# Layer-norm statistics of a coming batch made two slots sooner in a software-pipelined attention on one Trainium2 core

## The chip, the core and the metric

The kernel runs on one core of a Trainium2 chip. The core has five engines with an instruction list each: TensorE (PE in the profile, its weight loads apart as PEld), VectorE (DVE), ScalarE (ACT), GpSimd (POOL) and SyncE (SP, which here only issues transfers). They run side by side and meet through semaphores. The metric is device time in microseconds (us) from one launch, the median of several runs; lower is better.

## The reference, cut to what matters

The input is 16 batches of 256 tokens with 128 channels, and a context of 64 tokens with 64 channels for each batch. The program is two transformer layers; the second has two attentions and a mixture of experts. The change lies in the first attention of the first layer alone:

```
z = layernorm(x)                       # per token: mean and variance over 128 channels
q, k, v = z @ Wq + bq, z @ Wk + bk, z @ Wv + bv     # 16 heads of 8 channels
y = softmax(causal(q k^T / sqrt(8))) v
y = y + softmax((z @ Wcq + bcq) kc^T / sqrt(8)) vc  # kc, vc from the context
x = x + y @ Wp + bp
```

The statistics named in the title are the mean and the variance of each token, and the variance with 1e-5 added, from which GpSimd then makes the reciprocal of the standard deviation.

## The kernel before, in words

**Slots.** The first attention is written as a software pipeline of slots, ten (U = 10) to a batch of 256 tokens, which are two tiles of 128 tokens. Slot u of batch n is number 10n + u. Each engine's list is written out by a function of its own (`tensor_slot`, `vector_slot`, `scalar_slot`, `gpsimd_slot`), slot after slot, so the order on an engine is fixed when the program is built; at run time an engine only waits at semaphores. In slot u of batch n TensorE makes the scores of one unit of two (for the last two units eight) heads of that batch, ScalarE their exponentials, and GpSimd sets the masked part to zero (`gpsimd_select`, L792, on `a_prob`).

**Work for other batches.** The steps before and after the scores have their own offsets. A table such as `{0: -36, 1: -29}` says that part 0 of batch b is done in slot 10b - 36 and part 1 in slot 10b - 29; the function `batches` turns this into the parts that fall in a slot. Slot -36 is u = 4 of the batch four earlier. In the order of one batch's slots VectorE does the following.

- Slot 2: the fifth row maximum of the next batch (here called m4, L623; the eight of a batch are m0 to m7), then the output of token tile 0 of the batch before (use `e0`): a reciprocal (L661) and a product (L663).
- Slot 3: the output of token tile 1 (`e1`, L661 and L663), the output of the cross attention (`e2`, L668 and L670), and the sum of both (L673, `a_y<-a_y,a_yc`).
- Slot 4: the maximum m5 (L623), then the statistics of the batch four ahead: two BN_STATS (L151), two BN_AGGR (L155) and one TENSOR_SCALAR that adds 1e-5 (L160, `aln_tmp`).
- Slot 5: the maximum m6 over the cross scores (L618, two instructions). Slot 6: the biases of v and of the first tile's q and k (L643, L635), then m7 (L618).
- Slot 1: the normalisation of the batch three ahead (L188).

**The maxima.** Every row maximum is a product on TensorE (L510 for m4 and m5, L519 for m6 and m7, L501 for m0 to m3) into one pair of PSUM banks, which VectorE reads. TensorE writes the next only when VectorE is through with the one before:

```
        if n:
            nc.tensor.wait_ge(max_done, M * n + m)
```

In the last slots TensorE's list runs: m5 (slot 4), transposes of q (L398), scores, products with v (L535, L538), transposes of k (L404), m6 (slot 5), scores, the projections L389 and L381, m7 (slot 6).

**The ring.** Projections and outputs share a ring of two PSUM banks; TensorE waits until the use two places earlier has been read out. `e0`, `e1` and `e2` are uses of this ring that VectorE reads out; the transposes of q in slot 4 take the bank that `e1` leaves.

**GpSimd** reads `aln_tmp` in slot 10b - 34 (L171). Beside the masking it splits q and k into two float16 parts (L779, L784, L786), and in batches 1 to 11 one piece of the coming feed-forward's weights in slot 5 (L864, L866).

Of the kernel before, what the change touches and what calls it, by code (L numbers as in the profile page):

```python
# [242 lines left out]
def l0_attention(pr, mem, ffn, meanwhile):  # L243
# [81 lines left out]
    def batches(n, u, slots):  # L325

        pairs = [(part, *divmod(U * n + u - slot, U)) for part, slot in slots.items()]
        return [(part, batch) for part, batch, rest in pairs if rest == 0 and 0 <= batch < B]

    def projections(n, u):  # L330
        return batches(n, u, SLOT)
# [264 lines left out]
    def vector_normed(n, k):  # L596
        src = pr.x[:, 2 * n:2 * n + 2, :]
        if k == 0:
            nc.vector.wait_ge(pr.x_in[n // 2], 16)
            ln.vector_stats(n, src)  # L600
        else:
            if n >= 2:
                nc.vector.wait_ge(pro_full, ring.full(("z", n - 2)))
            ln.vector_normalise(n, z[n % 2], src).then_inc(z_ready, 1)

    def vector_max(n, m):
        kind, e, pair = maxima[m]
        pe, banks = slice(2 * e, 2 * e + 2), slice(max_bank(n, m), max_bank(n, m) + 2)
        nc.vector.wait_ge(max_full, M * n + m + 1)
        if m == 0 and n:  # L610
            nc.vector.wait_ge(pro_full, ring.full(("nm", n - 1)))
        if kind == "late":
            out, groups = nm[:, 1, pe, 0, 2 * pair:2 * pair + 2], 2
        elif kind == "early":
            out, groups = nm[:, 0, pe, 0, :], 4
        else:
            for t in range(2):
                inst = nc.vector.tensor_reduce(  # L618
                    nm[:, t, pe, 1, :], psum[:, banks, t * T:t * T + T].rearrange("p i (a b) -> p i a b", a=G), X,
                    ALU.max, negate=True)  # L620
            inst.then_inc(max_done, 1)
            return
        nc.vector.tensor_reduce(out, psum[:, banks, :].rearrange("p i (a b) -> p i a b", a=groups), X, ALU.max,  # L623
                                negate=True).then_inc(max_done, 1)

    def vector_projection(use):
        kind, n = use
        bank = bank_of(use)
        nc.vector.wait_ge(pro_full, ring.full(use))
        if kind in ("qk0", "qk1"):  # L630
            t = int(kind[2])
            nc.vector.wait_ge(bload, 16 * 4)
            if n:
                nc.vector.wait_ge(low, 3 * (n - 1) + t + 1)
            nc.vector.tensor_tensor(qf[t][:, :, :].rearrange("p a c -> p (a c)"), bank[:, 0:3 * C],  # L635
                                    bcat[:, 0:3, :].rearrange("p a c -> p (a c)"), ALU.add).then_inc(pro_v, 1)
        elif kind == "ck":
            if n:
                nc.vector.wait_ge(low, 3 * n)
            nc.vector.tensor_tensor(kcf[:, :], bank[0:TC, 0:C], bctx[0:TC, 0, :], ALU.add).then_inc(pro_v, 1)  # L640
        elif kind == "v":
            nc.vector.wait_ge(wrest, 16 * 7)
            nc.vector.tensor_tensor(V[n % 3][:, :, :, 0:D], bank[:, 0:T].rearrange("p (t h d) -> p t h d", t=2, d=D),  # L643
                                    bcat[:, 3, :].rearrange("p (h d) -> p h d", d=D).unsqueeze(1).to_broadcast([P, 2, H, D]),
                                    ALU.add).then_inc(pro_v, 1)
        elif kind == "cv":
            for a in range(2):
                half = slice(TC * a, TC * a + TC)
                heads = lambda m: m[half, :].rearrange("p (j i a d) -> p i a j d", j=4, a=2, d=D)
                for i in range(2):  # L650
                    inst = nc.vector.tensor_tensor(Vc[n % 3][half, i, :, a, 0:D], heads(bank[:, 0:C])[:, i, a, :, :],
                                                   heads(bctx[:, 1, :])[:, i, a, :, :], ALU.add)
            inst.then_inc(pro_v, 1)
        else:
            vector_epilogue(n, int(kind[1]), bank)
# [25 lines left out]
    def vector_slot(s):  # L681
        n, u = divmod(s, U)
        for m, batch in first_maxima(n, u):
            vector_max(batch, m)
        for use in projections(n, u):
            if DRAIN[use[0]] == "v":
                vector_projection(use)
        for m, batch in last_maxima(n, u):
            vector_max(batch, m)
        for k, batch in batches(n, u, {0: -36, 1: -29}):  # L690
            if batch:
                vector_normed(batch, k)
        if n in (B - 2, B - 1) and u in (2, 5):
            ffn.vector_normed(n - B + 2, u // 5)
# [125 lines left out]
    for slot in (tensor_slot, vector_slot, scalar_slot, gpsimd_slot):  # L820
        for s in range(U * FIRST, tail):
            slot(s)
    sync_program()
    return Tail(tail, last, tensor_slot, vector_slot, scalar_slot, gpsimd_slot, exp_done, U * B, ys_ready, 3 * B,
                av_done, NV * B, x_done)

# [2044 lines left out]
```

## Time and profile before

| what | us |
|---|---|
| median of three runs | 1407.14 |
| lowest and highest of the three | 1404.19, 1414.99 |
| the profiled execution, its own time | 1408.13 |
| its span, from the first instruction to the last | 1406.4 |
| TensorE busy in the span | 1322.3 |
| VectorE busy | 981.8 |
| ScalarE busy | 853.9 |
| GpSimd busy | 662.9 |

The mean granted clock of TensorE in this execution is 0.972 of its full speed. The first attention is the stretch from the start to about 345 us; from 63 us to 290 us it repeats batch by batch. Times in rows are counted from the start of the span. In a timeline row the first two numbers are the start and the duration, and brackets at its end give how long the engine stood idle before it and what ended that; two rows of one engine can overlap by some hundredths of a microsecond, since an instruction starts while the one before still drains.

### The profile page before, as it was taken

The page shows a single profiled execution, that of the slowest core. Times are in us where ns is not written, and L with a number is a line of the kernel's source. Part 1 is how long each engine was busy: PE and PEld are TensorE (multiplying, and loading weights), DVE is VectorE, ACT ScalarE, POOL GpSimd, SP SyncE. Part 2 cuts the span into 40 slices and gives each one's busy share as a digit, 9 for nine tenths or more (in the row PEclk, how much of TensorE's full clock was granted, in tenths as well). Part 3 has the DMA queues.
Part 4 walks back from the last instruction along what each step waited for, and adds up shares of the span by engine and source line. Part 5 has one row for each costly group of instructions (what it writes and reads, how often), then busy time and mean ns, then how long its engine had stood idle before and what let it go on. Part 6 is the DMA issues. An engine that isn't in the chain of part 4 may idle for free.

```text
span 1406.4 us, 44208 instructions
## 1 busy us (share of the span) xinstructions
PE 1322.3 (94%) x18558; PEld 864.0 (61%) x18558; DVE 981.8 (70%) x2242; ACT 853.9 (61%) x1349; POOL 662.9 (47%) x1134
## 2 busy tenths in 40 slices
PE   7999999988999998989999999998999999999895
PEld 4455555554555554466777777666767777677585
DVE  6788888875555454668888888664567887876243
ACT  3678777876665665567777777663456666532352
POOL 4455566542010002156676676453347776454265
PEclk8999999998999999999999999999989999998898
DMA  7000000000600000000010010021001111032451
GB/s 228 3 3 3 4 3 3 3 3 2 172 0 1 1 0 1 1 3 25 25 33 24 27 33 24 27 67 26 1 32 48 48 48 48 32 98 81 133 170 46
DMA packets 54742, 53.85 MB, mean 38 GB/s; under 512 B 8857, under 2 KB 48797, under 8 KB 54290
## 3 DMA queue, kind: packets, MB, share of 16 engines
q1 hardware_dynamic: 50642, 44.20, 10.2%
q0 software_dynamic: 2816, 6.11, 1.2%
q8 instruction: 148, 2.42, 0.7%
q10 hardware_dynamic: 1088, 0.72, 0.2%
q14 instruction: 48, 0.39, 0.1%
HBM read 20.34 MB, written 14.49 MB: 25 GB/s over the span
## 4 chain that ended last, share of the span: by engine, by line
PE 74%; DVE 14%; POOL 4%; ACT 3%; issue 3%; DMA 1%; SPq 1%; POOLq 0%; DVEq 0%; ACTq 0%
PE psum L1572 6%; DVE a_nm L623 5%; PE psum L1600 4%; PE psum L1234 4%; PE psum L960 4%; PE psum L961 4%; PE psum L962 4%; PE psum L1198 3%; PE psum L2623 3%; PE psum L1543 2%; PE psum L1584 2%; PE psum L2060 2%; PE psum L2598 1%; PE psum L535 1%; PE psum L2069 1%
## 5 line engine op out<-in xcount | busy, mean ns | idle before, releaser
L1655 DVE TENSOR_REDUCE b_nm<-psum 128x4 f16<-128x1024 f32 x128 | 156.6, 1223 | 52.1 <-PE psum L1577 51.4
L740 ACT ACTIVATE a_prob<-psum 128x768 f32<-128x768 f32 (+1 forms) x160 | 136.2, 853 | 53.5 <-PE psum L467 51.8
L623 DVE TENSOR_REDUCE a_nm<-psum 128x4 f16<-128x1024 f32 (+1 forms) x96 | 117.2, 1222 | 27.3 <-PE psum L480 26.2
L792 POOL TENSOR_SCALAR_AFFINE_SELECT a_prob<-a_prob 128x512 f32<-128x512 f32 x128 | 82.0, 641 | 109.0 <-ACT a_prob L740 108.8
L171 POOL TENSOR_TENSOR f_ln_rstd<-f_ln_tmp,pow_half 128x4 f32<-128x4 f32 x24 | 26.3, 1097 | 201.1 <-DVE f_ln_tmp L160 201.0
L1088 ACT ACTIVATE xo_sb<-psum,f_w_h_s 128x512 f32<-128x512 f32 x64 | 44.1, 689 | 88.2 <-PE psum L962 88.2
L1572 PE MATMUL psum<-b_QTh,b_KTh 32*128 32x256 f16 x512 | 70.4, 272 | 7.2 <-DVE b_nm L1655 5.2
L1577 PE MATMUL psum<-b_KTh,b_QTh 32*128 32x256 f16 x512 | 70.6, 273 | 0.0
L1572 PE MATMUL psum<-b_QTh,b_KTl 32*128 32x256 f16 x512 | 69.4, 268 | 0.0
L1572 PE MATMUL psum<-b_QTl,b_KTh 32*128 32x256 f16 x512 | 69.4, 267 | 0.0
L1577 PE MATMUL psum<-b_KTl,b_QTh 32*128 32x256 f16 x512 | 69.3, 268 | 0.0
L1577 PE MATMUL psum<-b_KTh,b_QTl 32*128 32x256 f16 x512 | 69.3, 268 | 0.0
L2741 POOL DMA_INDIRECT out_dram<-m_ys,m_number x40 | 42.1, 1053 | 42.7 <-DVE m_ys L2666 33.3
L1741 ACT ACTIVATE f_hT0h<-psum 128x1024 f32<-128x1024 f32 x32 | 32.8, 1024 | 45.2 <-PE psum L1584 45.2
L1029 DVE TENSOR_TENSOR f_hT1l<-xo_sb,f_hT1h 128x512 f16<-128x512 f32 x32 | 22.2, 693 | 47.6 <-ACT f_hT1h L1089 47.6
L1029 DVE TENSOR_TENSOR f_hlastl<-xo_sb,f_hlasth 128x512 f16<-128x512 f32 x32 | 22.2, 692 | 46.2 <-ACT f_hlasth L1089 46.2
L1778 POOL TENSOR_SCALAR_AFFINE_SELECT b_late<-f_hT0h 128x256 f32<-128x256 f32 x64 | 36.9, 599 | 37.1 <-ACT f_hT0h L1741 37.1
L960 PE MATMUL psum<-f_hT0h,f_h_wh 128*128 128x512 f16 x128 | 49.2, 384 | 5.3 <-DVE f_hT0l L1023 5.2
L961 PE MATMUL psum<-f_hT0l,f_h_wh 128*128 128x512 f16 x128 | 49.3, 385 | 0.0
L962 PE MATMUL psum<-f_hT0h,f_h_wl 128*128 128x512 f16 x128 | 49.2, 384 | 0.0
L1584 PE MATMUL psum<-b_nmT,b_group_row 32*128 32x256 f16 x512 | 49.0, 268 | 0.0
L960 PE MATMUL psum<-f_hT1h,f_h_wh 128*128 128x512 f16 x128 | 48.5, 379 | 0.0
(457 smaller groups left out, 4645.5 us busy)
## 6 DMA issues: line engine op xcount, KB each, us to landing
f_h_wh<-b_rden SPq DMA_DIRECT2D x64, 128.0 KB, 2.1
f_h_wh<-c_rden SPq DMA_DIRECT2D x64, 128.0 KB, 2.1
expert_in<-empty SPq DMA_DIRECT2D x8, 662.5 KB, 10.8
m_xt<-expert_in SPq DMA_DIRECT2D x7, 662.5 KB, 5.6
m_w<-in_L_ffn_w_dram SPq DMA_DIRECT2D x16, 256.0 KB, 2.5
x_sb<-in_x_dram SPq DMA_DIRECT2D x8, 256.0 KB, 4.1
f_w_h_w<-in_L_ffn_h_w_dram SPq DMA_DIRECT2D x2, 1024.0 KB, 7.6
out_dram<-m_send SPq DMA_DIRECT2D x8, 256.0 KB, 2.5
```

Of the source, the lines that this page charges most:

```text
L623: nc.vector.tensor_reduce(out, psum[:, banks, :].rearrange("p i (a b) -> p i a b", a=groups), X, ALU.max, negate=True).then_inc(max_done, 1)
L740: nc.scalar.activation(prob[unit % 5][:, :, 0:width], psum[:, first:first + 2, 0:width], ACT.Exp, scale=SCALE).then_inc(exp_done, 1)
L792: nc.gpsimd.affine_select(out=diagonal, in_=diagonal, compare_op=ALU.is_ge, fill=0.0, base=0, pattern=[[0, 4], [1, P]], channel_multiplier ...
L960: nc.tensor.matmul(bank, wh[:, k, m * P:m * P + P], xh[:, k, :], start=(k == 0), stop=False)
L961: nc.tensor.matmul(bank, wh[:, k, m * P:m * P + P], xl[:, k, :], start=False, stop=False)
L962: inst = nc.tensor.matmul(bank, wl[:, k, m * P:m * P + P], xh[:, k, :], start=False, stop=(k == K4 - 1))
L1234: inst = nc.tensor.matmul(bank[:, to], hT[n % 2][:, k, to], li3[:, k, :], start=(t == 0 and k == 0), stop=True, skip_group_check=True)
L1572: t.matmul(psum[:, first_bank + i, to], key[r, g, own], q[r, g, :], start=(k + first + second == 0), stop=False, skip_group_check=True)
L1577: inst = t.matmul(psum[:, 2 + i, to], q[r, g, own], key[r, g, :], start=(k + first + second == 0), stop=(first == 1), skip_group_check=True)
L1584: inst = t.matmul(psum[:, first_bank + i, k * T:k * T + T], self.group_row[r, g, :], self.nmT[n % 2][r, :], start=False, stop=True, skip_g ...
L1600: inst = t.matmul(self.pr.psum[D * j:D * j + D, 6, 0:T], self.group_col[:, g, :], self.prob[(unit + j // 2) % 4][:, j % 2, kb * T:kb * T + ...
L1655: v.tensor_reduce(self.nm[:, :, :].rearrange("p t (j r) -> p j t r", r=32)[:, 2 * e:2 * e + 2, :, g], self.pr.psum[:, 2:4, :].rearrange("p ...
```

## The change

One number: the statistics (part 0) move from slot 10b - 36 to slot 10b - 38, that is from u = 4 to u = 2 of the batch four earlier. In a slot they stand last, so they now follow `e0` of slot 2 and stand ahead of `e1` of slot 3. Nothing is added or removed.

```
-        for k, batch in batches(n, u, {0: -36, 1: -29}):
+        for k, batch in batches(n, u, {0: -38, 1: -29}):
             if batch:
                 vector_normed(batch, k)
```

`vector_normed(batch, 0)` is a wait for the tokens' load and the five instructions of `LayerNorm.vector_stats` (L151, L155, L160), with a wait for the engine's own results between the kinds.

VectorE, slots 2 to 5 of a batch in the regular stretch, before (each row is an instruction's line, its name, what it writes and reads, the shape; x2 stands for two):

```order
L661 RECIPROCAL a_den<-psum 128x16
L663 TENSOR_TENSOR a_y<-psum,a_den 128x128
L661 RECIPROCAL a_den<-psum 128x16
L663 TENSOR_TENSOR a_y<-psum,a_den 128x128
L668 RECIPROCAL a_denc<-psum 128x32
L670 TENSOR_TENSOR a_yc<-psum,a_denc 128x256
L673 TENSOR_TENSOR a_y<-a_y,a_yc 128x256
L623 TENSOR_REDUCE a_nm<-psum 128x2x4
L151 BN_STATS aln_stat<-x_sb 128x6 x2
L155 BN_AGGR aln_mv<-aln_stat 128x2 x2
L160 TENSOR_SCALAR aln_tmp<-aln_mv 128x2
L618 TENSOR_REDUCE a_nm<-psum 128x2x4 x2
```

The same place with the change:

```order
L661 RECIPROCAL a_den<-psum 128x16
L663 TENSOR_TENSOR a_y<-psum,a_den 128x128
L151 BN_STATS aln_stat<-x_sb 128x6 x2
L155 BN_AGGR aln_mv<-aln_stat 128x2 x2
L160 TENSOR_SCALAR aln_tmp<-aln_mv 128x2
L661 RECIPROCAL a_den<-psum 128x16
L663 TENSOR_TENSOR a_y<-psum,a_den 128x128
L668 RECIPROCAL a_denc<-psum 128x32
L670 TENSOR_TENSOR a_yc<-psum,a_denc 128x256
L673 TENSOR_TENSOR a_y<-a_y,a_yc 128x256
L623 TENSOR_REDUCE a_nm<-psum 128x2x4
L618 TENSOR_REDUCE a_nm<-psum 128x2x4 x2
```

The three rows of the statistics have passed `e1`, `e2`, their sum and m5 (the L623); m6 (the L618) now follows m5 at once. This holds for the statistics of batches 5 to 15, eleven times.

VectorE before the first scores, where there are no outputs yet (statistics of batch 3; those of batch 4 move in the same way), as one piece of the difference:

```order
 L188 TENSOR_SCALAR a_z<-x_sb,aln_mv,aln_rstd 128x128 x2
-L623 TENSOR_REDUCE a_nm<-psum 128x2x4 x2
+L623 TENSOR_REDUCE a_nm<-psum 128x2x4
 L151 BN_STATS aln_stat<-x_sb 128x6 x2
 L155 BN_AGGR aln_mv<-aln_stat 128x2 x2
 L160 TENSOR_SCALAR aln_tmp<-aln_mv 128x2
+L623 TENSOR_REDUCE a_nm<-psum 128x2x4
 L618 TENSOR_REDUCE a_nm<-psum 128x2x4 x2
```

Here the statistics pass one instruction, m5, and stand between m4 and m5. The statistics of batches 0, 1 and 2 keep their places. The lists of TensorE, ScalarE, GpSimd and SyncE are the same in both kernels.

## Rows read from the trace of the kernel before

**Rows 1.** The page, busy time of each engine and share of the span.

```profile
PE 1322.3 (94%) x18558; PEld 864.0 (61%) x18558; DVE 981.8 (70%) x2242; ACT 853.9 (61%) x1349; POOL 662.9 (47%) x1134
```

**Rows 2.** The chain of waits, batch 11: start, duration, what held the end.

```profile
250.00 0.05 issue
...
259.90 0.40 DVE aln_stat L151 x2
```

**Rows 3.** Stretch, length, busy PE, PEld, DVE, ACT, POOL, clock: batch 11, then 12.

```profile
254.47:273.63 19.16, 18.43 (x306) 10.91 (x303) 16.32 (x34) 14.93 (x23) 11.12 (x20) 1.00 0.01 3
270.16:289.07 18.91, 18.36 (x305) 10.88 (x303) 15.31 (x30) 14.93 (x23) 8.82 (x17) 1.00 0.01 3
```

**Rows 4.** Timeline of TensorE, batches 11 and 12: transposes of q, then m6, m7.

```profile
258.05 0.62 PE L398 MATMUL psum<-ident,a_tok 128*128 128x128 f16 x8
...
260.21 0.41 PE L519 MATMUL psum<-a_KcT,a_QT 32*128 32x64 f16 x16
...
262.49 0.32 PE L519 MATMUL psum<-a_KcT,a_QT 32*128 32x64 f16 x10 [0.18 <-DVE a_nm L618]
...
279.37 0.41 PE L519 MATMUL psum<-a_KcT,a_QT 32*128 32x64 f16 x16
...
281.40 0.32 PE L519 MATMUL psum<-a_KcT,a_QT 32*128 32x64 f16 x10
```

**Rows 5.** Waits, 62 to 282 us: in total, times, longest.

```profile
PE psum L519 <- DVE a_nm L618: 1.9, 11, 0.2
```

**Rows 6.** Timeline of VectorE, batch 11, slots 2 to 5.

```profile
255.96 0.29 DVE L663 TENSOR_TENSOR a_y<-psum,a_den 128x128 f32<-128x128 f32 x1
257.00 0.26 DVE L661 RECIPROCAL a_den<-psum 128x16 f32<-128x16 f32 x1 [0.75 <-PE psum L427]
257.29 0.29 DVE L663 TENSOR_TENSOR a_y<-psum,a_den 128x128 f32<-128x128 f32 x1
...
258.34 0.43 DVE L673 TENSOR_TENSOR a_y<-a_y,a_yc 128x256 f32<-128x256 f32 x1
258.68 1.22 DVE L623 TENSOR_REDUCE a_nm<-psum 128x8 f16<-128x1024 f32 x1
...
260.61 0.55 DVE L160 TENSOR_SCALAR aln_tmp<-aln_mv 128x2 f32<-128x2 f32 x1
261.06 1.28 DVE L618 TENSOR_REDUCE a_nm<-psum 128x8 f16<-128x512 f32 x2
```

**Rows 7.** Timeline of GpSimd over the same slots.

```profile
256.65 0.64 POOL L792 TENSOR_SCALAR_AFFINE_SELECT a_prob<-a_prob 128x512 f32<-128x512 f32 x1
...
257.70 0.42 POOL L786 TENSOR_TENSOR a_kctok<-a_kcf,a_kctok 64x128 f16<-64x128 f32 x1
258.60 0.66 POOL L792 TENSOR_SCALAR_AFFINE_SELECT a_prob<-a_prob 128x512 f32<-128x512 f32 x1 [0.47 <-ACT a_prob L740]
260.50 0.64 POOL L792 TENSOR_SCALAR_AFFINE_SELECT a_prob<-a_prob 128x512 f32<-128x512 f32 x1 [1.24 <-ACT a_prob L740]
261.08 0.61 POOL L864 CAST f_w_wh<-f_w_w_w 128x512 f16<-128x512 f32 x1
```

**Rows 8.** Line L160 over the program: durations in ns, lowest, median, highest.

```profile
L160 DVE TENSOR_SCALAR aln_tmp<-aln_mv x16: 168/541/546, 4.5 to 260.6; 128x2 f32<-128x2 f32 x16
```

**Rows 9.** Timelines of VectorE and GpSimd, batch 14: two meetings.

```profile
308.56 0.43 DVE L679 TENSOR_TENSOR x_sb<-x_sb,a_res 128x256 f32<-128x256 f32 x1
...
315.20 0.75 DVE L673 TENSOR_TENSOR a_y<-a_y,a_yc 128x256 f32<-128x256 f32 x1
...
308.62 0.86 POOL L792 TENSOR_SCALAR_AFFINE_SELECT a_prob<-a_prob 128x512 f32<-128x512 f32 x1 [1.12 <-ACT a_prob L740]
...
315.02 0.65 POOL L792 TENSOR_SCALAR_AFFINE_SELECT a_prob<-a_prob 128x512 f32<-128x512 f32 x1
```

**Rows 10.** Timeline of VectorE ahead of the regular stretch: m5 in each.

```profile
29.37 1.22 DVE L623 TENSOR_REDUCE a_nm<-psum 128x8 f16<-128x1024 f32 x1 [0.60 <-PE psum L480]
...
47.69 1.22 DVE L623 TENSOR_REDUCE a_nm<-psum 128x8 f16<-128x1024 f32 x1 [1.13 <-PE psum L480]
```

## The prediction

> **What bounds the kernel now.** The page comes first: TensorE is busy for 94% of the span, VectorE for 70% [rows 1]. So an edit on VectorE pays only where TensorE stands still for it. The second view is the chain of waits. In a batch of the regular stretch the statistics stand in it, right behind m5: they begin at 259.90 [rows 2], and m6 follows at 261.06 [rows 6], so the chain gives them 1.16 us a batch. That is not yet their price, since the chain only says which work came last, not by how much. The third view says that: the stretch table [rows 3]. Batch 11 makes the last statistics, batch 12 none. Their periods are 19.16 and 18.91 us at the same granted clock of 1.00, so the statistics cost **0.25 us a batch** where they stand now. The timeline of TensorE puts the loss in one place [rows 4]: from m6 to m7 it takes 262.49 - 260.21 = 2.28 us in batch 11, with a wait of 0.18 for m6's reading on VectorE, and 281.40 - 279.37 = 2.03 us in batch 12, without a wait. The waits say how often: 11 times [rows 5], once for each of the batches whose statistics the order lists show moving past the outputs. The reader is to see that VectorE's 1.16 us and TensorE's 0.25 us are the same event, and that TensorE's own 2.03 us cover the rest.
>
> **What the change removes.** With the statistics gone from between m5 and m6, VectorE is free for m6 as it is in batch 12. If nothing else moves, the 2.28 become 2.03: 11 x 0.25 = 2.75 us. The statistics of batches 3 and 4, which also move, are costed below.
>
> **What the change puts in the way.** In the new place there is an idle time: VectorE waits 0.75 us for e1 [rows 6]. The block begins when e0's product ends, at 255.96 + 0.29 = 256.25 [rows 6]. From the first BN_STATS to the start of L160 it takes 260.61 - 259.90 = 0.71 us [rows 2, 6], so L160 starts at 256.96. There it meets GpSimd's masking, which runs from 256.65 [rows 7]. The old place shows what that does: L160 takes 0.17 us alone and 0.54 to 0.55 beside a masking [rows 8], and the instruction behind it starts 261.06 - 260.50 = 0.56 us after the masking did [rows 6, 7]. So e1's reciprocal starts at 256.65 + 0.56 = 257.21 instead of 257.00, **0.21 us late**. Without the meeting it would be at 257.13 at most, 0.13 late; this is the lower end.
>
> **What the 0.21 us reach.** Everything on VectorE up to m5 shifts by it, one instruction after the other.
> - e1's product ends at 257.29 + 0.29 + 0.21 = 257.79 [rows 6]; TensorE's transposes of q, which take e1's bank, start at 258.05 [rows 4]. Covered by 0.26; with that gone, TensorE would lose there what is over it.
> - m5 ends at 258.68 + 1.22 + 0.21 = 260.11 [rows 6]. From the end of a maximum to TensorE's next product the chain shows 0.05 us [rows 2], so m6 could start at 260.16; TensorE comes to it at 260.21 [rows 4]. Covered, by 0.05 us only. From a delay of 0.26 us on, TensorE waits here for what is over it, and from 0.51 us on (0.26 + 0.25) the change loses.
> - The sum of both outputs, L673, starts at 258.34 + 0.21 = 258.55, and GpSimd's next masking at 258.60 [rows 6, 7]. Both read SBUF, and two meetings show that the earlier one holds the other up [rows 9]. At 308.56 VectorE's sum of two tiles is 0.06 us ahead of a masking: the sum takes its 0.43, the masking 0.86 instead of 0.63. At 315.20 L673 is 0.18 us behind one: it takes 0.75 instead of 0.43. Here VectorE is ahead by 0.05, so I take the first case: the masking grows to about 0.86 and ends at 259.46, over 1 us before GpSimd's next work at 260.50 [rows 7]. Nobody feels it.
> - GpSimd reads L160's result only in slot 6; it comes some 4 us sooner than before, so no wait is added.
>
> Ahead of the regular stretch m5 waits 0.60 and 1.13 us for TensorE [rows 10], and the moved block (0.71 + 0.17 = 0.88 us, or with a masking up to 1.26) fits in or pushes m5 by 0.28 at most, where the m6 behind it is not waited for either. I cost this at nothing; if that cover failed it were two times 0.3 us at most.
>
> A rule is weighed against the meeting of L160 and the masking. The row's answer is a delay of 0.21 us and a gain of 2.75 us. The Trainium skill (SBUF — State Buffer, section "Who interferes with whom") says that VectorE and GpSimd share a pair of ports as an exclusive lock, and that the one which starts first holds it "for the whole instruction". By that, L160 would start only when the masking's recorded time is over, at 257.29, and e1 0.08 us later (0.17 less the usual overlap of 0.09), at 257.37: TensorE would wait 0.37 - 0.26 = 0.11 us at m6, and the gain by the page, an estimate, would be 11 x 0.14 = 1.5 us. In the old place the row differs: the next instruction starts 0.08 us before the masking's recorded end. I go by the row.
>
> **Sum.** The gain is 2.75 us on TensorE. The profiled execution took 1408.13 us (its span 1406.4 and some 1.7 around it), so it would become 1405.4. It stands 1.0 us above the median of the three runs, 1407.14; from the median the forecast is **1404.4 us**.
>
> **The rivals.**
> - *L673 loses the race* (slower). It decides at 0.05 us. If the masking at 258.60 gets in first, m5 starts only when that masking is done. In the meeting at 315.02 L673 ended at 315.95, 0.93 us after the masking's start [rows 9]; m5 starts 0.09 before L673's end (258.34 + 0.43 against 258.68 [rows 6]), thus 0.84 after the masking's start, at 259.44. It ends at 260.66, TensorE's m6 starts at 260.71 instead of 260.21, m7 2.03 later at 262.74 against 262.49 now: 0.25 lost a batch, 2.75 us in all, **1409.9 us**. For it: the margin is smaller than the 0.06 seen. Against: 0.06 was enough. The skill's page (SBUF — State Buffer, same section) names such an instruction, with two inputs in SBUF, as one that contends with GpSimd's reads, the first to start winning; the two meetings agree.
> - *No gain*: the wait moves from m7 to m6. For a delay of about 0.5 us at e1, twice what I have, the gain is used up: **1407.1 us**. It needs L160 to be held longer than in the old place, for instance because GpSimd goes on without a pause behind this masking.
> - *GpSimd keeps L160 out until it pauses*, at 257.70 + 0.42 = 258.12 [rows 7] (slower). Then e1 starts at about 258.20, 1.20 late; TensorE waits 0.94 at m6, less 0.25: 0.69 x 11 = 7.6 us, **1414.7 us**. Against: in the old place too a cast followed the masking at once, at 261.08 [rows 7], and VectorE's next instruction began at 261.06.
> - *The chain's price is the true one*: 11 x 1.16 = 12.8 us, **1394.4 us**. Against: batch 12, which has no statistics at all, is only 0.25 us shorter [rows 3].
>
> **Chances.** The forecast 0.58; the lost race 0.22; no gain 0.13; GpSimd keeping L160 out 0.03; the chain's price 0.02; something that these views don't show, 0.02. No gain up to a lost race lie at 1407.1 to 1409.9; the three runs lie 3 below and 8 above their median, so a median of some runs may be off by about 2 by itself. The range is 1401.5 to 1410.5. A measurement of this kernel can't tell less than about 1% (14 us) from no change; for that a batch would have to change by 14 / 11 = 1.3 us, more than the whole block. Faster by over 1%: 0.02. Slower by over 1%: 0.02. Within 1%: 0.96.
>
> **What would show it.** In the changed kernel's timeline: L160 between e0 and e1, again at about 0.54 us or less; e1's reciprocal about 0.2 us after TensorE's transposes let it; L673 at 0.43 and the masking beside it at about 0.86 (the race won) or L673 at about 0.9 (lost); TensorE without a wait at m7, 2.03 us after m6, and a period of 18.91 us in batches 1 to 11. I am wrong if the period stays at 19.16 with a new wait at m6, or if it changes although the 2.28 do not.

## The result, and the profile after

The changed kernel takes **1404.13 us** (median of 20 runs, 1402.5 to 1411.84) against 1408.1 us for the kernel before (median of 20 runs beside them, 1403.96 to 1414.99). The ratio is 0.9974 with a 95% interval of 0.9962 to 0.9985: it is faster by 0.26%, or 2.1 to 5.4 us. The forecast was 1404.4 us and within 1%.

The profiled execution took 1402.5 us, its span 1400.8. The first row of its page stands beside [rows 1]:

```profile
PE 1315.5 (94%) x18555; PEld 862.1 (62%) x18558; DVE 980.5 (70%) x2242; ACT 853.3 (61%) x1349; POOL 665.9 (48%) x1134
```

The page says nothing of a change of this size: VectorE is as busy as before. The stretch table says it. Here are an early batch and batch 11 of the changed kernel; columns as in [rows 3]: stretch, length, busy PE, PEld, DVE, ACT and POOL with their instructions, granted clock, DMA share, GB/s.

```profile
79.88:98.79 18.91, 18.35 (x306) 10.86 (x303) 16.20 (x35) 14.92 (x22) 11.35 (x20) 1.00 0.02 4
...
253.54:272.45 18.91, 18.35 (x306) 10.86 (x303) 16.20 (x34) 14.92 (x23) 11.35 (x20) 1.00 0.01 3
```

The batch that makes statistics now has the period that only the batch without them had, 18.91 us in place of 19.16, at the same granted clock of 1.00. All of batches 1 to 11 have it.

VectorE of the changed kernel, batch 11, from e0's product to m6 (start, duration, engine, line, operation; in square brackets the idle time before it and what ended it):

```profile
255.04 0.29 DVE L663 TENSOR_TENSOR a_y<-psum,a_den 128x128 f32<-128x128 f32 x1
255.25 0.47 DVE L151 BATCH_NORM_STATS2 aln_stat<-x_sb 128x6 f32<-128x128 f32 x2
255.75 0.25 DVE L155 BATCH_NORM_AGGREGATE aln_mv<-aln_stat 128x2 f32<-128x6 f32 x2
256.04 0.35 DVE L160 TENSOR_SCALAR aln_tmp<-aln_mv 128x2 f32<-128x2 f32 x1
256.30 0.24 DVE L661 RECIPROCAL a_den<-psum 128x16 f32<-128x16 f32 x1
256.58 0.29 DVE L663 TENSOR_TENSOR a_y<-psum,a_den 128x128 f32<-128x128 f32 x1
...
257.63 0.42 DVE L673 TENSOR_TENSOR a_y<-a_y,a_yc 128x256 f32<-128x256 f32 x1
257.97 1.22 DVE L623 TENSOR_REDUCE a_nm<-psum 128x8 f16<-128x1024 f32 x1
...
259.78 1.29 DVE L618 TENSOR_REDUCE a_nm<-psum 128x8 f16<-128x512 f32 x2 [0.59 <-PE psum L519]
```

The statistics stand between e0's product and e1's reciprocal, and fill the idle time of 0.75 us that stood there [rows 6]. The idle time is now behind m5, where VectorE waits 0.59 us for TensorE's product of m6. Who waits for whom has turned round.

GpSimd of the same batch, the two maskings (L792) that VectorE meets there:

```profile
255.73 0.64 POOL L792 TENSOR_SCALAR_AFFINE_SELECT a_prob<-a_prob 128x512 f32<-128x512 f32 x1
...
257.66 0.88 POOL L792 TENSOR_SCALAR_AFFINE_SELECT a_prob<-a_prob 128x512 f32<-128x512 f32 x1 [0.45 <-ACT a_prob L740]
```

L160 meets the first and takes 0.35 us; the next VectorE instruction starts at 256.30, 0.57 us after the masking did. At the second, L673 starts at 257.63, 0.03 us ahead: it keeps its 0.42 us, and the masking takes 0.88 in place of 0.66 [rows 7].

TensorE of the changed kernel, batch 11: transposes of q, of k, then m6 and m7.

```profile
257.12 0.62 PE L398 MATMUL psum<-ident,a_tok 128*128 128x128 f16 x8
...
258.73 0.62 PE L404 MATMUL psum<-ident,a_tok 128*128 128x128 f16 x8
259.33 0.41 PE L519 MATMUL psum<-a_KcT,a_QT 32*128 32x64 f16 x16
...
261.31 0.32 PE L519 MATMUL psum<-a_KcT,a_QT 32*128 32x64 f16 x10
```

No row carries a marked wait. From m6 to m7 it is 1.98 us in place of 2.28. The wait list of the attention stretch agrees: the row of [rows 5] is gone, and in its place VectorE waits for TensorE (in total, times, longest; one of the twelve is batch 12's, which stood there before too):

```profile
DVE a_nm L618 <- PE psum L519: 7.3, 12, 0.8
```

**Where the difference of the two profiles lies.** They differ by 5.6 us, more than the change explains. The fifth maximum (m4) of batch 1, where the regular stretch begins, stands in the two timelines of VectorE as follows, the kernel before first:

```profile
62.95 1.23 DVE L623 TENSOR_REDUCE a_nm<-psum 128x8 f16<-128x1024 f32 x1 [0.21 <-PE psum L480]
```

```profile
64.51 1.22 DVE L623 TENSOR_REDUCE a_nm<-psum 128x8 f16<-128x1024 f32 x1 [0.22 <-PE psum L480]
```

Here the changed kernel is 1.56 us *behind*. At m7 of batch 12 it is ahead: before it starts at 281.40 [rows 4], after in this row of TensorE's timeline.

```profile
280.23 0.32 PE L519 MATMUL psum<-a_KcT,a_QT 32*128 32x64 f16 x10
```

That is 1.17 us ahead, so the regular stretch gave 1.56 + 1.17 = 2.73 us. A line of the next stages still has the same lead at its last use; line L1655, durations in ns (lowest, median, highest), first and last start, before and then after:

```profile
L1655 DVE TENSOR_REDUCE b_nm<-psum x128: 1167/1231/1233, 575.1 to 918.3; 128x4 f16<-128x1024 f32 x128
```

```profile
L1655 DVE TENSOR_REDUCE b_nm<-psum x128: 1167/1231/1233, 573.9 to 917.1; 128x4 f16<-128x1024 f32 x128
```

The lead is 1.2 us at 918.3. The other 4.4 us of the 5.6 arise behind 918 us, where both kernels run the same code, and are no part of the change. The granted clock goes with such differences. Its mean over the first 60 us (the third number from a row's end, ahead of DMA share and GB/s) in the profile of before, and then of after:

```profile
0.00:60.00 60.00, 49.25 (x539) 26.18 (x539) 42.02 (x115) 27.98 (x41) 26.09 (x62) 0.89 0.44 135
```

```profile
0.00:60.00 60.00, 46.95 (x514) 26.26 (x515) 41.73 (x114) 26.91 (x40) 25.35 (x60) 0.80 0.44 135
```

It was 0.89 and 0.80, a mean over stretches at 2.4 and at 1.2 GHz, and the lower one is the kernel that is late at 63 us. From 1290 to 1330 us it was 0.79 before and 0.87 after. In the attention's regular stretch (60 to 290 us) it is 1.00 in both, and there the profiles can be set side by side to 0.01 us.

### The profile page after: what moved, and what is told of

It is laid out like the page before. It is cut to its first block, busy times and chain, and to the rows that moved or that the text cites. A ratio compares the mean times of both kernels' runs of the same rounds, so it can differ in the third digit from the quotient of the medians.

```text
span 1400.8 us, 44205 instructions
## 1 busy us (share of the span) xinstructions
PE 1315.5 (94%) x18555; PEld 862.1 (62%) x18558; DVE 980.5 (70%) x2242; ACT 853.3 (61%) x1349; POOL 665.9 (48%) x1134
## 4 chain that ended last, share of the span: by engine, by line
PE 73%; DVE 12%; POOL 6%; ACT 3%; issue 3%; DMA 1%; SPq 1%; POOLq 0%; DVEq 0%; ACTq 0%
PE psum L1572 6%; DVE a_nm L623 4%; PE psum L1600 4%; PE psum L1234 4%; PE psum L960 4%; PE psum L961 4%; PE psum L962 4%; PE psum L1198 3%; PE psum L2623 3%; PE psum L535 2%; PE psum L1543 2%; PE psum L381 2%; PE psum L1584 2%; DVE c_nm L2113 2%; PE psum L2598 1%
## 5 line engine op out<-in xcount | busy, mean ns | idle before, releaser
L1655 DVE TENSOR_REDUCE b_nm<-psum 128x4 f16<-128x1024 f32 x128 | 156.5, 1223 | 52.3 <-PE psum L1577 51.6
L792 POOL TENSOR_SCALAR_AFFINE_SELECT a_prob<-a_prob 128x512 f32<-128x512 f32 x128 | 84.2, 658 | 109.1 <-ACT a_prob L740 109.0
L623 DVE TENSOR_REDUCE a_nm<-psum 128x4 f16<-128x1024 f32 (+1 forms) x96 | 117.1, 1221 | 25.9 <-PE psum L480 24.7
L618 DVE TENSOR_REDUCE a_nm<-psum 128x8 f16<-128x512 f32 x64 | 41.0, 683 | 13.1 <-PE psum L519 13.1
```

The costliest lines, as they stand in the source:

```text
L792: nc.gpsimd.affine_select(out=diagonal, in_=diagonal, compare_op=ALU.is_ge, fill=0.0, base=0, pattern=[[0, 4], [1, P]], channel_multiplier ...
L1655: v.tensor_reduce(self.nm[:, :, :].rearrange("p t (j r) -> p j t r", r=32)[:, 2 * e:2 * e + 2, :, g], self.pr.psum[:, 2:4, :].rearrange("p ...
```

## The experiments

Each was timed beside the kernel before on one chip; the median of that kernel there was 1408.49 us (35 runs) for the first group and 1407.85 us (31 runs) for the second. The period is that of a batch of the regular stretch, at a granted clock of 1.00.

**The kernel before, once more.** No edit: how far does a run, and a profile, wander with no change at all?

> The kernel before, unchanged, once more. Its time differs from itself by nothing but scatter: a ratio within 0.998 to 1.002. In its timeline the eleven waits of TensorE at m7 (0.17 to 0.18 us each) and the period of 19.16 us stand again, to 0.01 us. Outside the regular stretch the two executions differ: the stretches at half the granted clock ahead of 53 us and after 290 us lie elsewhere, which by itself moves the end by 1 to 4 us. If my reading of the rest of the gain as scatter is wrong (rival: the change shortens the start or the later stages), those stretches lie in the same places as in the first profile of the kernel before.

1408.0 us, ratio 0.9999 (0.9975 to 1.0023), period 19.16, eleven waits at m7. Its first 60 us:

```profile
0.00:60.00 60.00, 47.27 (x515) 26.20 (x515) 41.22 (x114) 26.48 (x39) 25.32 (x60) 0.80 0.48 135
```

The granted clock is 0.80 as in the changed kernel's profile, and from 60 us on its instructions come up to 2.0 us later than in the first profile of the same code. So the late start seen after needs no cause in the change. Over the 35 runs of the kernel before, the time follows the run's mean granted clock with a correlation of -0.92, some 0.79 us for each 0.001.

**The changed kernel, once more.**

> The changed kernel once more, on the same chip as the three others. 2.75 us faster than before (ratio 0.998), period 18.91, L673 ahead of the masking in all eleven batches. If the race between L673 and the masking is as close as the 0.03 us in the first profile, it may be lost in some batches here; each such batch would take about 0.4 us more.

1405.36 us, ratio 0.9978 (0.9958 to 0.9998). The stretch table of its regular stretch:

```profile
83.10:102.01 18.91, 18.35 (x306) 10.86 (x302) 16.20 (x35) 14.92 (x23) 11.33 (x21) 1.00 0.01 4
```

The period repeats, though the first 60 us had a granted clock of only 0.72 in this profile. Its closest race, in the timelines of VectorE and GpSimd:

```profile
70.96 0.42 DVE L673 TENSOR_TENSOR a_y<-a_y,a_yc 128x256 f32<-128x256 f32 x1
...
70.97 0.91 POOL L792 TENSOR_SCALAR_AFFINE_SELECT a_prob<-a_prob 128x512 f32<-128x512 f32 x1 [0.43 <-ACT a_prob L740]
```

L673 is ahead by 0.01 us and still keeps its 0.42 us; the masking takes 0.91. The race was won in all eleven batches of both profiles.

**Only the regular batches moved** (statistics of batches 5 to 15), the two at the start left where they were.

```
-        for k, batch in batches(n, u, {0: -36, 1: -29}):
+        for k, batch in batches(n, u, {0: -38}):
+            if batch >= 5:
+                vector_normed(batch, k)
+        for k, batch in batches(n, u, {0: -36}):
+            if batch and not batch >= 5:
+                vector_normed(batch, k)
+        for k, batch in batches(n, u, {1: -29}):
```

> Only the statistics of batches 5 to 15 stand two slots sooner; those of batches 3 and 4 stay where they were. Theory (the whole effect is TensorE's wait at m7, 0.25 us in each of eleven batches): 2.75 us faster than before, the same time as the full change within 1 us, period 18.91. Rival (the start takes part): if the moved statistics of batches 3 and 4 cost the 1.3 us that the profile of the change shows up to 62 us, this kernel is 1.3 us faster than the full change, about 4 us faster than before; if they gain the rest of the measured 4 us, it is 1.2 us slower than the full change.

1407.52 us, ratio 0.9995 (0.9975 to 1.0015). The stretch table:

```profile
79.60:98.51 18.91, 18.36 (x310) 10.87 (x302) 16.20 (x35) 14.93 (x23) 11.34 (x20) 1.00 0.01 3
```

The period is 18.91 and the waits at m7 are gone. Against the profile of before, TensorE's instructions lie 0.10 us earlier at 40 us and 2.81 us earlier at 263 to 280 us. So the regular stretch gave 2.71 us, for 2.75 forecast. The ratio shows only 0.7 us of it (1.4 us, give or take 1.0, when a straight line in the granted clock puts the runs at equal clock). Its interval is -3.5 to +2.1 us and holds -2.75: the timing doesn't contradict the trace, but it doesn't confirm it either, and why it shows so little stays open.

**Only the start moved** (batches 3 and 4).

```
-        for k, batch in batches(n, u, {0: -36, 1: -29}):
+        for k, batch in batches(n, u, {0: -38}):
+            if batch in (3, 4):
+                vector_normed(batch, k)
+        for k, batch in batches(n, u, {0: -36}):
+            if batch and not batch in (3, 4):
+                vector_normed(batch, k)
+        for k, batch in batches(n, u, {1: -29}):
```

> Only the statistics of batches 3 and 4 stand two slots sooner; those of batches 5 to 15 stay. Theory: no difference from before beyond scatter (0 +- 1.5 us), period 19.16 with the eleven waits. Rival (the start takes part): 1.3 us slower than before, or 1.2 us faster if the rest of the measured gain comes from there.

1407.67 us, ratio 1.0012 (0.9988 to 1.0035). Its stretch table and its waits:

```profile
79.60:98.76 19.16, 18.42 (x306) 10.90 (x302) 16.32 (x35) 14.93 (x23) 11.12 (x20) 1.00 0.01 3
```

```profile
PE psum L519 <- DVE a_nm L618: 2.0, 11, 0.2
```

Period and eleven waits are those of before, and from 40 us to the end of the attention TensorE's instructions lie 0.05 to 0.07 us ahead of the first profile of before. The two moved blocks at the start cost nothing.

**One slot sooner in place of two**: behind L673 and ahead of m5.

```
-        for k, batch in batches(n, u, {0: -36, 1: -29}):
+        for k, batch in batches(n, u, {0: -37, 1: -29}):
```

> The statistics in slot 10b - 37: behind the sum of both outputs (L673) and ahead of m5, where VectorE has no idle time. Theory (what counts is when m5 ends against TensorE's arrival at m6): L160 starts after the masking is over and takes 0.17, so m5 starts 0.87 us later than with no statistics in front of it, TensorE waits at m6 for about 0.6 us, period 18.91 + 0.6 = 19.5 us, about 4 us slower than before. Rival (any place off m5 to m6 is as good as slot 10b - 38, because VectorE is idle 30% of the time anyway): period 18.91, 2.75 us faster than before.

1414.02 us, ratio 1.0042 (1.0019 to 1.0064): slower. The stretch table, then VectorE, then TensorE at m6 and m7:

```profile
84.78:104.26 19.48, 18.17 (x306) 10.75 (x302) 16.05 (x36) 15.04 (x23) 11.17 (x21) 1.00 0.01 3
```

```profile
208.51 0.48 DVE L151 BATCH_NORM_STATS2 aln_stat<-x_sb 128x6 f32<-128x128 f32 x2
...
209.31 0.17 DVE L160 TENSOR_SCALAR aln_tmp<-aln_mv 128x2 f32<-128x2 f32 x1
209.39 1.22 DVE L623 TENSOR_REDUCE a_nm<-psum 128x8 f16<-128x1024 f32 x1
```

```profile
210.75 0.32 PE L519 MATMUL psum<-a_KcT,a_QT 32*128 32x64 f16 x10 [0.65 <-DVE a_nm L623]
...
212.63 0.32 PE L519 MATMUL psum<-a_KcT,a_QT 32*128 32x64 f16 x10
```

There is no idle time in this slot. Here L160 meets no masking and takes 0.17 us, and still the block puts m5 off by 209.39 - 208.51 = 0.88 us, which TensorE pays at m6 with a wait of 0.65 for the reading of m5 (L623). The period is 0.57 over 18.91; part of the wait is made up, since from m6 to m7 TensorE then takes 212.63 - 210.75 = 1.88 us, where batch 12 of before takes 2.03. It is the idle time at e1 that makes the new place free, not the mere distance from m6.

**One extra BN_STATS in the new place** (result unused), batches 5 and on: does the order of L673 and the masking decide?

```
+    spare = pr.sb("a_spare", [P, 11, 1, 6], F32, mem)
...
             ln.vector_stats(n, src)
+            if n >= 5:
+                for t in range(1):
+                    nc.vector.bn_stats(spare[:, n - 5, t, :], src[:, t % 2, :])
```

> The changed kernel with one BN_STATS more behind L160 for batches 5 to 15, its result unused: 0.20 us more ahead of e1. Theory (the race): L673 now comes 0.16 us after the masking's start and loses; it takes 0.75 or more, m5 starts 0.84 us after the masking did, TensorE waits about 0.45 us at m6: period 19.35, 4.8 us slower than the change, 2.1 slower than before. Rival (no race, a plain delay): L673 keeps its 0.43, TensorE waits 0.20 - 0.09 = 0.11 us at m6: period 19.02, 1.2 us slower than the change.

1409.29 us, ratio 1.0006 (0.9986 to 1.0025). Four lines are added, so here and in the next two L627 is the maximum's L623, L667 is L663, L677 is L673 and L796 the masking's L792; on TensorE L520 is L519 and L399 is L398. Stretch table, VectorE, GpSimd, TensorE at m6:

```profile
81.38:100.72 19.34, 18.16 (x306) 10.76 (x302) 16.66 (x36) 14.99 (x23) 11.09 (x21) 1.00 0.01 3
```

```profile
202.84 0.28 DVE L604 BATCH_NORM_STATS2 a_spare<-x_sb 128x6 f32<-128x128 f32 x1
...
204.36 0.76 DVE L677 TENSOR_TENSOR a_y<-a_y,a_yc 128x256 f32<-128x256 f32 x1
205.04 1.21 DVE L627 TENSOR_REDUCE a_nm<-psum 128x8 f16<-128x1024 f32 x1
```

```profile
204.21 0.63 POOL L796 TENSOR_SCALAR_AFFINE_SELECT a_prob<-a_prob 128x512 f32<-128x512 f32 x1 [0.46 <-ACT a_prob L744]
```

```profile
206.40 0.32 PE L520 MATMUL psum<-a_KcT,a_QT 32*128 32x64 f16 x10 [0.51 <-DVE a_nm L627]
```

Now the masking is first, by 0.15 us: it keeps its 0.63, and L673 takes 0.76. m5 starts 0.83 us after the masking, and TensorE's m6 206.40 - 204.21 = 2.19 us after it, with a wait of 0.51. An addition of some 0.2 us to VectorE makes the period 0.43 us longer, because it turns the order round.

**Two extra BN_STATS**: the same edit with range(2). If the meeting decides, twice the addition costs no more; if the delay itself does, it costs more.

> As the one before, with two BN_STATS more: 0.40 us ahead of e1. Theory (the race): L673 comes 0.36 us after the masking's start and is let go at the same moment, so nothing is added to the kernel with one more: period 19.35 again. Rival (a plain delay): 0.20 us more than with one, period 19.22.

Stretch table, VectorE, GpSimd, TensorE at m6:

```profile
79.52:98.86 19.34, 18.22 (x306) 10.76 (x302) 16.66 (x37) 14.93 (x23) 11.12 (x21) 1.00 0.01 3
```

```profile
202.71 0.57 DVE L677 TENSOR_TENSOR a_y<-a_y,a_yc 128x256 f32<-128x256 f32 x1
203.20 1.21 DVE L627 TENSOR_REDUCE a_nm<-psum 128x8 f16<-128x1024 f32 x1
```

```profile
202.36 0.64 POOL L796 TENSOR_SCALAR_AFFINE_SELECT a_prob<-a_prob 128x512 f32<-128x512 f32 x1 [0.46 <-ACT a_prob L744]
```

```profile
204.55 0.32 PE L520 MATMUL psum<-a_KcT,a_QT 32*128 32x64 f16 x10 [0.32 <-DVE a_nm L627]
```

The period is 19.34 again. L673 comes 0.35 us behind the masking and takes 0.57: it is released at the same moment, m5 starts 0.84 us after the masking, nearly as with one extra, and m6 again 2.19 us after it. The marked wait at m6 is only 0.32 us, for 0.51 with one extra; the other 0.19 is lost earlier, at the transposes of q, where it is not marked. So the wait list alone would show a gain that the period doesn't have. The timing was 1414.07 us, ratio 1.0045 (1.0022 to 1.0068), more than a period 0.18 us above that of before accounts for (11 x 0.18 = 2.0 us, the interval begins at 3.1). Its runs had a lower mean clock (0.967 in the median); put at equal clock they stand 3.0 us, give or take 1.3, above, which takes in the 2.0. Whether anything is left of the excess stays open.

**Four extra BN_STATS**: the same edit with range(4). The delay is then large enough to be late beyond the masking.

> As the two before, with four BN_STATS more: 0.80 us ahead of e1, the block nearly doubled. Theory: L673 comes 0.76 us after the masking's start, when the masking is over, and takes its 0.43; m5 is late by the full 0.80, 0.09 of it covered at m6: period 18.91 + 0.71 = 19.62, 7.8 us slower than the change and 5 slower than before. Rival (VectorE's idle 30% takes it in): period below 19.2.

1411.37 us, ratio 1.0022 (1.0003 to 1.0041). Stretch table, VectorE, GpSimd, TensorE:

```profile
81.83:101.41 19.58, 18.30 (x306) 10.82 (x302) 16.89 (x39) 14.93 (x23) 11.10 (x21) 1.00 0.01 3
```

```profile
206.85 0.42 DVE L677 TENSOR_TENSOR a_y<-a_y,a_yc 128x256 f32<-128x256 f32 x1
```

```profile
206.12 0.64 POOL L796 TENSOR_SCALAR_AFFINE_SELECT a_prob<-a_prob 128x512 f32<-128x512 f32 x1 [0.46 <-ACT a_prob L744]
```

```profile
206.15 0.62 PE L399 MATMUL psum<-ident,a_tok 128*128 128x128 f16 x8 [0.51 <-DVE a_y L667]
...
208.56 0.32 PE L520 MATMUL psum<-a_KcT,a_QT 32*128 32x64 f16 x10 [0.17 <-DVE a_nm L627]
```

L673 comes after the masking's end and is back at 0.42 us, but the period is 0.24 us longer than with two extra. TensorE now waits in two places: 0.51 us at the transposes of q, where e1's bank is not yet read, and still 0.17 us at m6 for the reading of m5. Together that is 0.68 us, and the period is 0.67 over 18.91. The first wait is the cover of 0.26 us which the prediction put there, used up; the second is on the path that the expectation named, and it comes last.

**All the timings at equal clock.** A straight line in the granted clock through the runs of each kernel and those of the kernel before beside them gives these differences in us, each give or take 1.0 to 1.3, with 11 times the difference of the periods in brackets: the kernel before once more +0.3 (0), the changed one once more -2.6 (-2.8), the regular batches alone -1.4 (-2.8), the start alone +0.2 (0), one slot sooner +4.5 (+3.5), one extra +1.1 (+2.0), two +3.0 (+2.0), four +3.4 (+4.6). Only the regular batches alone lie further from the periods than that.

## Why the prediction was right, step by step

- **What bounds it.** The step was that the statistics cost the 0.25 us by which a batch with them is longer, not the 1.16 us that the chain of waits gives them. The period went from 19.16 to 18.91 in eleven batches, and 2.73 us can be read off the two profiles for 2.75 forecast. The rival of the chain's price would have given 12.8 us.
- **The delay of e1.** Forecast: its reciprocal 0.56 us after the masking's start, 0.21 late. It started 0.57 after (256.30 - 255.73). Against TensorE's transposes of q it is 257.12 - 256.30 = 0.82 ahead, where it was 258.05 - 257.00 = 1.05 [rows 4, 6]: 0.23 late. The rule of the Trainium skill (SBUF — State Buffer, section "Who interferes with whom"), by which the lock is held "for the whole instruction", would, by the estimate in the prediction, have made it 0.37 late and the period 19.02. The row differs: VectorE went on 0.07 us before the masking's recorded end of 0.64, and the period is 18.91.
- **The cover of 0.05 us at m6.** Here the sum is right by luck: two terms were off, with opposite signs. The first is the hand-over from the end of a maximum to TensorE's next product. The prediction took 0.05 us from another place of the chain, the row at 250.00 [rows 2], which stands between an L623 and the product L501. At m6 and m7 it is 0.14 to 0.15: at m7 in the kernel before 262.49 - (261.06 + 1.28) [rows 4, 6], and at m6 in the changed one 259.33 - (257.97 + 1.22). With 0.14 the prediction's own sum gives m6 at 260.25, 0.04 us behind TensorE, and no cover. So it came: from the transposes of k (L404) to m6 the changed kernel takes 259.33 - 258.73 = 0.60 us, where batches 11 and 12 of before take 0.55 (L404 in the timeline of TensorE before; m6 in [rows 4]):

```profile
259.66 0.62 PE L404 MATMUL psum<-ident,a_tok 128*128 128x128 f16 x8
...
278.82 0.62 PE L404 MATMUL psum<-ident,a_tok 128*128 128x128 f16 x8
```

  TensorE is held at m6 for about 0.05 us, too short to be marked. The second term is the time from m6 to m7, taken as a fixed 2.03 us. It is 1.98 in the changed kernel, and from the transposes of k to m7 TensorE takes 261.31 - 258.73 = 2.58 us, as batch 12 does (281.40 - 278.82), so the 0.05 us are made up and the period loses nothing. With the statistics one slot sooner, m6 to m7 takes only 1.88 us. What makes up the time is not shown.
- **The race of L673.** Forecast: won by 0.05 us, masking at 0.86. Won by 0.01 to 0.05 us in all eleven batches, masking at 0.87 to 0.91, felt by nobody. The extra BN_STATS show the rival was real: with one, m5 starts 0.83 us after the masking, for the 0.84 worked out, and the period is 19.34. The price given for it, a period of 19.16 + 0.25 = 19.41, was 0.07 us a batch too high, by the same two terms: a hand-over 0.09 us longer, and 0.15 us made up from m6 to m7.
- **The start** was costed at nothing, and it cost nothing: with that part alone TensorE is no later than before from 40 us on.
- **GpSimd keeping L160 out** until it pauses (7.6 us) did not come, and of **the wait that only moves to m6** only the 0.05 us above, which cost nothing.
- **The timed difference.** The time of 1404.13 is near the forecast partly by chance: the sum stood on a median of 1407.14, and the 20 runs beside the changed kernel have 1408.1. The difference measured, 4.0 us, is above 2.75, whose ratio of 0.9980 lies inside the interval. The runs differ by up to 11 us with the granted clock at the start and in the late stages, and the rest of the difference was not told apart from that. What is shown by the profiles is 2.73 us. The prediction held that a measurement here can't tell less than about 1% from no change; the interval, 0.12% to either side, was much narrower.

## What to carry to other kernels

A step that stands in the chain of waits is worth no more than the difference to a period without it; look for such a period (here the batch that has no statistics) before you believe the chain's share. A hand-over is read at the place where it is used: 0.05 us in one place of this kernel was 0.14 in another, and the prediction had only 0.10 us to set against it. An engine's idle share is not free room: the same block was free in one slot, cost 0.57 us a batch one slot further on, and had room for less than one more small instruction, because the next meeting with another engine was 0.03 us away. Where runs scatter by 0.3%, an edit of 0.2% is judged by periods in stretches of equal clock, and the start and the end of the program are left out of the comparison.

## What the runs showed of the hardware that was not expected

- A held instruction was let go at the same moment, however early it came: L673 0.15 us behind the masking took 0.76, 0.35 us behind 0.57, and m5 followed 0.83 and 0.84 us after the masking's start. L160 0.11 us behind took 0.55 [rows 6, 7], 0.31 us behind 0.35, and the next instruction followed 0.56 and 0.57 us after the masking's start. In a timeline the wait shows as a longer duration, not as a later start.
- A lead of 0.01 us was enough to win, and the winner took no longer for it (0.42 us). The masking took 0.87 to 0.91 us then, in place of 0.63.
- An instruction on only 128x2 elements is held too: L160 takes 0.17 us alone and 0.35 beside the masking; in the changed kernel its median is 0.35, where it was 0.54 [rows 8]:

```profile
L160 DVE TENSOR_SCALAR aln_tmp<-aln_mv x16: 169/352/408, 4.5 to 256.0; 128x2 f32<-128x2 f32 x16
```

- The two BN_STATS take 0.47 to 0.48 us in the old place and the new, whether GpSimd is at work or not.
- The granted clock over the first 60 us of the same code was 0.80 and 0.89 in two profiles of the kernel before, and 0.72 and 0.80 in two of the changed one.
